# The norms, scales, shifts, column sums and stores around the two last FFNs move into the FFN stages

## The diff under test

- The stages n4 and r4 are gone. In the graph FFN, VectorE takes the statistics of the mixer rows during the first half; during the second half it normalizes them group by group, multiplies by the gain and adds them to x. Their shift rides on the second bias that the stage ao adds to x.
- The stage n7 is gone. In the second half of the graph FFN each group that is complete gets its statistics, its square root on ScalarE, its normalized rows on VectorE, its transposes on TensorE into two of the four hidden banks, and the copy to xt on ScalarE, which writes the column sums as well.
- The routing reads these sums instead of reducing all of xt, and it no longer adds the second bias to the rows: the expert FFN does so, group by group, in its first half.
- The stages n8 and r8 are gone. In the expert FFN GpSimd adds the shift to x, and in the second half VectorE finishes each group (statistics, normalized rows, gain, addition), which SyncE then stores.
- The loops over groups in both FFNs are written out instead of hardware loops, and n6 writes its rows to q instead of work. One more clear of the semaphores stands ahead of the routing.

The diff, without the allocations and without the parts of the expert FFN that equal the graph FFN's (weights, TensorE):

```diff
-def stage_ffn(nc, sh, name, parts, w1_of, w2_of, b1_of, function, weight_of, into):
...
+def stage_ffg(nc, sh, w1_of, w2_of, b1_of, mix_gain):
...
+        def blocks_of(q):
+            return range(FB) if q == 0 else (2, 3, 0, 1)
         with nc.Block() as block:
             @block.sync
             def _(sp):
+                for q in range(2):
+                    sp.dma_start(w1[:, q], w1_of(q)).then_inc(weights_in[q], 16)
+                    sp.dma_start(w2[:, q], w2_of(q)).then_inc(weights_in[q], 16)
+                    sp.dma_start(b1[:, q], b1_of(q)).then_inc(weights_in[q], 16)
+                sp.dma_start(gain[:, :], mix_gain.partition_broadcast(P)).then_inc(gain_in, 16)
             @block.tensor
             def _(pe):
+                def turn(g):
+                    pe.wait_ge(rows_ready, g + 1)
+                    for j in range(GROUPS[g][1]):
+                        for k in range(KB):
+                            last = pe.transpose(up[:, k, j * P:(j + 1) * P], sh.xn[:, g * GT + j, k * P:(k + 1) * P],
+                                                sh.ident[:, :])
+                    last.then_inc(turn_ready, 1)
+                for q in range(2):
+                    pe.wait_ge(weights_in[q], 48)
+                    for g, tiles in GROUPS:
+                        n = q * NGR + g
+                        for i, m in enumerate(blocks_of(q)):
+                            if q == 1 and g >= 2 and m == 0:
+                                pe.wait_ge(turn_kept, g - 1)
+                            for k in range(KB):
+                                last = pe.matmul(up[:, m, 0:tiles * P], w1[:, q, k, m * P:(m + 1) * P],
+                                                 sh.xt[:, k, g * GT * P:(g * GT + tiles) * P],
+                                                 start=(k == 0), stop=(k == KB - 1))
+                            last.then_inc(up_ready, 1)
+                        if n >= 1:
+                            pe.wait_ge(summed, n)
+                        for i, m in enumerate(blocks_of(q)):
+                            pe.wait_ge(hidden_ready, FB * n + i + 1)
+                            for j in range(tiles):
+                                last = pe.matmul(down[:, j, 0:D], hidden[:, m, j * P:(j + 1) * P], w2[:, q, m, :],
+                                                 start=(i == 0), stop=(i == FB - 1))
+                        last.then_inc(down_ready, 1)
+                        if q == 1 and g >= 1:
+                            turn(g - 1)
+                turn(NGR - 1)
             @block.scalar
             def _(act):
+                def root(g):
+                    act.wait_ge(var_ready, g + 1)
+                    t = slice(g * GT, g * GT + GROUPS[g][1])
+                    act.activation(std[:, 1, t], var[:, 1, t], ACT.Sqrt).then_inc(std_ready, 1)
+                def keep(g):
+                    act.wait_ge(turn_ready, g + 1)
+                    c = g * GT * P
+                    w = min(GROUPS[g][1] * P, N - c)
+                    for k in range(KB):
+                        last = act.activation(sh.xt[:, k, c:c + w], up[:, k, 0:w], ACT.Copy,
+                                              accum_out=sh.col_sums[:, k, g:g + 1])
+                        if w < GROUPS[g][1] * P:
+                            last = act.activation(sh.xt[:, k, c + w:NP], up[:, k, w:NP - c], ACT.Copy)
+                    last.then_inc(turn_kept, 1)
+                for q in range(2):
+                    for g, tiles in GROUPS:
+                        n = q * NGR + g
+                        if n >= 1:
+                            act.wait_ge(down_ready, n)
+                        for i, m in enumerate(blocks_of(q)):
+                            act.wait_ge(up_ready, FB * n + i + 1)
+                            act.activation(hidden[:, m, 0:tiles * P], up[:, m, 0:tiles * P], ACT.Gelu,
+                                           bias=b1[:, q, m:m + 1]).then_inc(hidden_ready, 1)
+                        if q == 1 and g >= 1:
+                            root(g - 1)
+                            keep(g - 1)
+                    if q == 0:
+                        act.wait_ge(mix_var, 1)
+                        act.activation(std[:, 0, :], var[:, 0, :], ACT.Sqrt).then_inc(mix_std, 1)
+                root(NGR - 1)
+                keep(NGR - 1)
             @block.vector
             def _(dve):
+                def measure(n, of, g):
+                    tiles = range(g * GT, g * GT + GROUPS[g][1])
+                    for t in tiles:
+                        dve.bn_stats(stats[:, n, t, :], of[:, t, :])
+                    dve.drain()
+                    for t in tiles:
+                        dve.bn_aggr(mean_var[:, n, t, :], stats[:, n, t, :])
+                    dve.drain()
+                def scale(n, t):
+                    dve.reciprocal(rstd[:, n, t], std[:, n, t])
+                    dve.drain()
+                def normed(n, to, of, t):
+                    return dve.tensor_scalar(to[:, t, :], of[:, t, :], mean_var[:, n, t, 0:1], rstd[:, n, t:t + 1],
+                                             ALU.subtract, ALU.mult)
+                def gather(q, g):
+                    dve.wait_ge(down_ready, q * NGR + g + 1)
+                    for j in range(GROUPS[g][1]):
+                        t = g * GT + j
+                        last = dve.scalar_tensor_tensor(out=sh.x[:, t, :], in0=down[:, j, 0:D], scalar=sh.beta[:, 0:1],
+                                                        in1=sh.x[:, t, :], op0=ALU.mult, op1=ALU.add)
+                    last.then_inc(summed, 1)
+                def finish(g):
+                    dve.wait_ge(std_ready, g + 1)
+                    scale(1, slice(g * GT, g * GT + GROUPS[g][1]))
+                    for t in range(g * GT, g * GT + GROUPS[g][1]):
+                        last = normed(1, sh.xn, sh.x, t)
+                    last.then_inc(rows_ready, 1)
+                for g, tiles in GROUPS:
+                    measure(0, sh.work, g)
+                    if g == NGR - 1:
+                        dve.tensor_scalar(var[:, 0, :], mean_var[:, 0, :, 1], EPS, None, ALU.add).then_inc(mix_var, 1)
+                    gather(0, g)
+                dve.wait_ge(gain_in, 16)
+                dve.wait_ge(mix_std, 1)
+                scale(0, slice(0, NT))
+                for g, tiles in GROUPS:
+                    a = slice(g * GT, g * GT + tiles)
+                    for t in range(g * GT, g * GT + tiles):
+                        normed(0, sh.work, sh.work, t)
+                    dve.drain()
+                    dve.tensor_tensor(sh.work[:, a, :], sh.work[:, a, :],
+                                      gain[:, :].unsqueeze(1).to_broadcast([P, tiles, D]), ALU.mult)
+                    if g >= 1:
+                        finish(g - 1)
+                    gather(1, g)
+                    dve.drain()
+                    dve.tensor_tensor(sh.x[:, a, :], sh.x[:, a, :], sh.work[:, a, :], ALU.add)
+                    dve.drain()
+                    measure(1, sh.x, g)
+                    dve.tensor_scalar(var[:, 1, a], mean_var[:, 1, a, 1], EPS, None, ALU.add).then_inc(var_ready, 1)
+                finish(NGR - 1)
...
+def stage_ffx(nc, sh, w1_of, w2_of, b1_of, gamma, beta, out):
...
+                for n, v in enumerate((gamma, beta)):
+                    sp.dma_start(affine[:, n, :], v.partition_broadcast(P)).then_inc(affine_in, 16)
+                for g, tiles in GROUPS:
+                    sp.wait_ge(added, g + 1)
+                    a, z = g * GT * P, min(N, (g * GT + tiles) * P)
+                    if z - a == tiles * P:
+                        sp.dma_start(out[a:z, :].rearrange("(t p) f -> p t f", p=P),
+                                     sh.x[:, g * GT:g * GT + tiles, :]).then_inc(stored, 16)
+                    else:
+                        sp.dma_start(out[a:z, :], sh.x[0:z - a, g * GT, :]).then_inc(stored, 16)
+                sp.wait_ge(stored, 16 * NGR)
...
+            @block.scalar
+            def _(act):
+                def root(g):
+                    act.wait_ge(var_ready, g + 1)
+                    t = slice(g * GT, g * GT + GROUPS[g][1])
+                    act.activation(std[:, t], var[:, t], ACT.Sqrt).then_inc(std_ready, 1)
+                for q in range(2):
+                    for g, tiles in GROUPS:
+                        n = q * NGR + g
+                        if n >= 1:
+                            act.wait_ge(down_ready, n)
+                        for m in range(FB):
+                            act.wait_ge(up_ready, FB * n + m + 1)
+                            act.activation(hidden[:, m, 0:tiles * P], up[:, m, 0:tiles * P], ACT.Gelu,
+                                           bias=b1[:, q, m:m + 1]).then_inc(hidden_ready, 1)
+                        if q == 1 and g >= 1:
+                            root(g - 1)
+                root(NGR - 1)
+            @block.gpsimd
+            def _(pool):
```

(140 more changed lines are left out.)

54 lines of the change are left out of this document (added).

## The computation

```python
# x: (3125, 256); xn = layernorm(x)
# graph branch, after the edge attention
g  = xn + alpha * attn_out                                  # attn_out = (...) @ Wo + bo
gn = layernorm(g, ln2_g, ln2_b)
g  = g + beta * (gelu(gn @ W1 + b1) @ W2 + b2)              # 256 -> 1024 -> 256
# mixer branch; m + ff is ready when the edge attention ends
m  = layernorm(m + ff, mix_ln2_g, mix_ln2_b)
x  = x + g + m
# last FFN: 8 experts of 512, the same 2 for every row
xn = layernorm(x)
logits = mean(xn, over rows) @ Wr + br                      # softmax, capacity, softmax, top 2
e, w   = top2(...)
y  = sum(w[i] * (gelu(xn @ W1[e[i]] + b1[e[i]]) @ W2[e[i]] + b2[e[i]]) for i in range(2))
x  = x + layernorm(y + xn, gamma, beta)
```

## Baseline

| | |
|---|---|
| time, median of 3 runs | 4178.6 us (4175.66 to 4182.76) |
| profiled execution: time | 4175.13 us |
| profiled execution: span | 4173.5 us |
| TensorE matmuls busy (PE) | 3092.1 us, 74% of the span |
| VectorE busy (DVE) | 2297.8 us, 55% |
| ScalarE busy (ACT) | 1688.2 us, 40% |
| GpSimd busy (POOL) | 1947.1 us, 47% |

### Profiler output for the unedited kernel

The page is one execution under the profiler, slowest core; times in us unless marked ns, Lnnn a source line. Parts: engine busy times, 40 slices in busy tenths (PEclk is TensorE's granted clock), DMA queues, the critical chain, the costliest instruction groups (busy, mean ns, idle before and its releaser), DMA issues. The chain is left out here.

```text
span 4173.5 us, 62571 instructions
## 1 busy us (share of the span) xinstructions
PE 3092.1 (74%) x13267; PEld 2399.9 (58%) x13268; DVE 2297.8 (55%) x5155; ACT 1688.2 (40%) x3836; POOL 1947.1 (47%) x1857
## 2 busy tenths in 40 slices
PE   2587777777777389418645999999999998369594
PEld 1466666666654168415424777777777776246362
DVE  5244343333445100243567999999999997821414
ACT  1333333333341023111214777777777775132221
POOL 2477777777730410310107676666666664300101
PEclk9777777777877589759867999999999999679797
DMA  5455555555510156422016777777777775100000
GB/s 156 153 144 142 144 146 143 142 142 145 146 48 1 57 185 211 138 94 76 0 36 202 213 219 216 212 216 219 216 216 215 214 220 155 39 20 0 21 0 33
DMA packets 347042, 552.78 MB, mean 132 GB/s; under 512 B 169815, under 2 KB 230755, under 8 KB 343093
## 3 DMA queue, kind: packets, MB, share of 16 engines
q0 software_dynamic: 114432, 353.45, 29.8%
q1 hardware_dynamic: 232289, 197.83, 16.5%
q10 hardware_dynamic: 260, 0.80, 0.1%
HBM read 489.26 MB, written 63.83 MB: 133 GB/s over the span
## 5 line engine op out<-in xcount | busy, mean ns | idle before, releaser
L2239 POOL DMA_INDIRECT store<-kv_d,flash_index x832 | 893.2, 1074 | 401.1 <-issue 227.3
L814 POOL DMA_INDIRECT agg_rows<-xn_d,agg_index x832 | 792.0, 952 | 321.0 <-issue 224.5
L839 ACT ACTIVATE agg_rows<-agg_rows,weight_of 128x256 f32<-128x256 f32 x832 | 368.4, 499 | 607.6 <-DMA agg_rows<-xn_d,agg_index 605.8
L989 PE MATMUL agg_sums<-agg_rows,agg_member 128*128 128x257 f32 x1664 | 512.0, 475 | 134.3 <-DVE agg_member L918 129.9
L989 PEld LDWEIGHTS agg_sums<-agg_rows,agg_member 128*128 128x128 f32 x1664 | 396.7, 244 | 231.3 <-issue 99.8
L925 DVE TENSOR_TENSOR acc<-acc,agg_sums 128x257 f32 x416 | 176.5, 424 | 587.8 <-PE agg_sums L989 500.5
L2264 PE MATMUL flash_query<-q,flash_mem_t 128*128 x1664 | 410.8, 390 | 50.3 <-DVE store L2472 40.0
L2277 PE MATMUL flash_sums<-store,flash_member 128*128 128x264 f32 x1664 | 424.1, 388 | 2.2 <-DVE store L2537 2.2
L2264 PEld LDWEIGHTS flash_query<-q,flash_mem_t 128*128 128x128 f32 x1664 | 311.9, 192 | 103.1 <-issue 62.5
L981 PE MATMUL agg_edge<-agg_we,agg_feats 65*128 65x32 f32 x1664 | 274.7, 335 | 112.2 <-DMA agg_feats<-in_ef_t_dram 112.2
L2277 PEld LDWEIGHTS flash_sums<-store,flash_member 128*128 128x128 f32 x1664 | 314.3, 191 | 60.0 <-issue 2.4
(11 more groups left out here) (409 smaller groups left out, 4756.4 us busy)
## 6 DMA issues: line engine op xcount, KB each, us to landing
expert_w<-in_L_ffn_W_dram SPq DMA_DIRECT2D x64, 512.0 KB, 4.5
agg_feats<-in_ef_t_dram SPq DMA_DIRECT2D x52, 512.0 KB, 6.9
flash_goal<-goal_d SPq DMA_DIRECT2D x52, 512.0 KB, 4.2
agg_rows<-xn_d,agg_index POOLq DMA_INDIRECT x832, 2.8
ep_d<-agg_ep SPq DMA_DIRECT2D x52, 256.0 KB, 3.1
store<-kv_d,flash_index POOLq DMA_INDIRECT x832, 4.3
flash_ep<-ep_d SPq DMA_DIRECT2D x416, 32.0 KB
flash_flags<-flags_d SPq DMA_DIRECT2D x416, 32.0 KB
```

The lines of the kernel that those rows point to most:

```text
L814: pool.indirect_dma_start(rows[:, q, 0:D], None, sh.xn_d, bass.IndirectOffsetOnAxis(ap=index[:, q:q + 1], axis=0)).then_inc(gathered[u], 16)
L839: act.activation(rows[:, q, 0:D], rows[:, q, 0:D], ACT.Copy, scale=sh.weight_of[:, bass.ds((UI * i + u) * SUBS + k, 1)]).then_inc(weighted, 1)
L989: last = pe.matmul(sums[:, u % 4, 0:W], member[:, u % WI * SUBS + k, :], rows[:, q, :], start=(k == 0), stop=(k == SUBS - 1))
L2239: pool.indirect_dma_start(ring[:, s, :], None, sh.kv_d, bass.IndirectOffsetOnAxis(ap=index[:, s:s + 1], axis=0)).then_inc(gathered[p][g], 16)
```

## Measured

| | before | after |
|---|---|---|
| time, median | 4178.52 us (4175.66 to 4182.76) | 4061.11 us (4058.89 to 4064.93) |
| span of the profiled execution | 4173.5 us | 4057.2 us |
| PE / DVE / ACT / POOL busy | 3092.1 / 2297.8 / 1688.2 / 1947.1 us | 3096.2 / 2274.9 / 1703.0 / 1908.2 us |

What follows compares the result with a forecast made beforehand. The prediction took TensorE to bound both FFNs, with the stages around them in series and TensorE idle or nearly so. Savings of 49 + 3 + 15 + 46 = 113 us gave 4066 us, range 4052 to 4082 us.

Steps and rivals of the forecast that it cites:

- Hidden work does not hold TensorE up: Both FFNs: moved vector work hides beside TensorE as long as it fits a group's period of about 14 us.
- Behind the expert FFN: From the last full group to the end: 64.6 us before, 46 us saved.
- The forecast tail of 19 us: Behind the expert FFN: the last groups' finish, addition and store, estimated at 19 us.
- Ahead of the attention output: Stages ahead of the attention output: 51.6 us go, less 2.5 us of queueing, 49 us saved.
- the wait of the attention output's loads: Attention output: its weights queue behind the rows being read back, put at 2.5 us.
- Graph FFN and its norm: Last full group to routing, 27 us before: a 16 us chain stays, transposes add some 8 us, 3 us saved.
- The transposes: Graph FFN: those of the first five groups lengthen TensorE's own work by some 8 us at full clock.
- The chain behind it: Between graph FFN and routing: statistics, root, rows, transposes and copy for the last five tiles, estimated at 16 us.
- Routing: Bias additions of 11.0 us go, the 6.66 us reduction becomes a weights wait, about 3.5 us saved: 15 us together.
- The rival: Both FFNs: merged chains make each of 28 groups wait 4.5 us, 126 us, so 4192 us; chance of slower 0.01.
- the upper end: FFNs: a milder stall, in the second halves alone, would give the range's upper end, 4082 us.
- the lower end: A shorter tail and a warmer TensorE clock in the attention output would give the range's lower end, 4052 us.

## Afterwards

### Why the prediction was right, and where its terms missed

The prediction was 4066 us, within 4052 to 4082; the kernel took 4061.1 us, 117 us less than before. The main cause is the one forecast: the row-wise work of serial stages ahead of, between and behind the FFNs, in which TensorE stood idle or nearly so, was moved into groups of matmuls in which VectorE had much slack (6.63 us busy of 50), and TensorE did not slow down for it.

- **Hidden work does not hold TensorE up: right.** In the second half of the expert FFN VectorE's busy time is 26.57 us of 50, and TensorE's 50.00 of 50 at full clock; a group takes 13.77 us, as before. In the second half of the graph FFN VectorE works 44.61 us of 72, and TensorE 72.00 of 72. With the mixer's stages put back as they were, the graph FFN's period stayed at 14.65 us, and from its first full group's add to its last one's it took 158.8 us with the mixer's work in it and without.
- **Behind the expert FFN, forecast 46 us: 48.2 us.** From the last full group's add to the end it was 64.6 us and is 16.5 us. With the same work begun only behind the last product it was 51.1 us. So 34.6 us were won by hiding VectorE's work and 13.6 us by its new form, with GpSimd's shift, which that kernel still hid. The forecast tail of 19 us was sized too long. Its passes of gain and addition take 1.23 us for four tiles, where the rows of the stages that it replaces (3.03 and 2.49 us for five tiles, with GpSimd's passes beside them) pointed to 2.0 to 2.4 us. The page of the kernel before had the better price, for a pass of the edge attention with the same size and two inputs:

```profile
L2465 DVE TENSOR_TENSOR store<-store,flash_ep 128x1024 f32<-128x1024 f32 x208 | 252.9, 1216 | 8.3 <-DMA flash_ep<-ep_d 8.3
```

- **Ahead of the attention output, forecast 49 us: 44.1 us.** The step that missed is the wait of the attention output's loads behind x and xn, 3.2 MB each, which are read back from DRAM at the end of the edge attention. It was put at 2.5 us; the stage grew by 7.0 us (65.1 to 72.1). With those loads issued ahead of the readbacks it was 67.4 us: 4.7 us are the queue behind 3.2 MB that land 10.7 us after their issue, and 2.3 us remain, of which 2.0 us are the later start of VectorE (8.0 us behind the first load's issue against 6.0). In two further kernels, which have the added load but a stage between the last readback and the loads, this stage took 67.3 and 67.7 us; how the 2.3 us divide between the load and the rest is not shown. The Trainium skill, "DMA: Bandwidth & Descriptors", section "Queues, rings and completion order", says that each DMA engine consumes the descriptors of one ring in order; the trace agrees, as loads issued from 1.1 us behind the readback released VectorE 2.9 us after the readback had landed.
- **Where these 44 us come from.** From the last readback to the attention output's first load it is 1.1 us in the changed kernel. With the two mixer stages put back as they were it was 52.7 us, and with the statistics, rows and gain as one stage of VectorE alone, the addition left in the FFN, 29.0 us. So at least 27.8 us are work hidden beside matmuls. Of the other 23.7 us, 12.45 us are the addition, which is now hidden too, in passes of 1.23 us; about 7.3 us are the gain (15.15 us before, 6 passes of 1.23 us and one of 0.43 us now), and about 3.8 us the wait for the rows of gain and shift.
- **Graph FFN and its norm, forecast 3 us: 11.4 us.** All its terms were sized too large. VectorE's work per group, put at 12 us, sums to 9.0 us in the rows; it fitted either way. The transposes were put at 8 us; they lengthen a group by 0.87 us (14.65 against 13.77 without them), and four groups' transposes lie ahead of the last full group's add: from the first full group's add to that one it is 158.8 us, against 155.4 us before and 155.3 us with the stage put back. The whole stretch from the first weights grew by only 2.6 us, as the first add comes 22.2 us behind the weights' issue instead of 23.0 us; it came after 21.0 to 22.2 us in the other kernels, and why it varies is not shown. The chain behind it was put at 16 us and is 13.2 us. With that stage put back on its own, and the routing's long reduction with it, the kernel took 11.4 us more, and the stretches concerned 14.2 us more.
- **Routing, forecast 15 us: 15.4 us.** The reduction of 6.66 us became one of 0.17 us and gave way to the wait for the routing's weights, as forecast: TensorE's first product there comes 3.0 us after the reduction's start instead of 7.1 us. The other 11 us are by the rows the bias additions, which moved into the expert FFN.
- **What cancels in the sum.** The misses were 5 us too much in one place and 12 us too little in the others: 113 us forecast against 120.4 us in the stretches that the change touches. The unchanged code ahead of the last readback ended 4.1 us later in this profile, and 1.5 to 3.2 us later in four of the other kernels with it. The profiled execution of the kernel before was a short one (4175.1 us against a median of 4178.5 us), which may be part of it; the cause is not shown. The later head brought the time nearer to the forecast, and that is luck: 120.4 us off the time before would have been 4058 us.
- **The rival and the bounds.** Merged chains that hold every group up by 4.5 us, and so 4192 us, did not come: no group is longer, other than by its transposes. Nor was there a stall in the second halves alone, the reason given for the upper end. Of the two reasons given for the lower end, the shorter tail came. A warmer clock in the attention output did not matter: from VectorE's first instruction on, the stage took 59.6 us at a mean granted clock of 0.81, against 59.1 us at 0.79 before.

The kernel still had some time in it: with the attention output's loads issued first it took 4053.5 us (ratio 0.9694, interval 0.9678 to 0.9711, overlapping that of 4061.1 us), and its stage was 4.7 us shorter.

### What to carry to other kernels

A row-wise stage next to a matmul stage can be hidden nearly whole if the matmul's groups leave the vector engine slack: compare the work per group with the group's period (here 9.0 us of 14.65), and then cost only the chain of the last group and what TensorE itself takes on. When a stage is removed, look at what its time had covered: here a readback of 3.2 MB, in whose queue the next stage's small loads then stood. Take a pass's price from rows in which GpSimd has no pass of its own beside it, or say that it is an upper bound.

### What was not expected of the hardware

A VectorE pass with two inputs in SBUF can take far longer while GpSimd runs a pass of its own. In the changed kernel's timeline the same addition of the bias to four tiles appears before and during GpSimd's shift:

```profile
3862.33 1.22 DVE L1919 TENSOR_TENSOR store<-store,b_row 128x1024 f32<-128x1024 f32 x1 [0.31 <-PEq L2961]
...
3873.83 14.28 POOL L1888 TENSOR_TENSOR store<-store,ffx_affine 128x1280 f32<-128x1280 f32 x5 [250.42 <-DMA ffx_affine<-in_L_ffn_beta_dram]
...
3887.07 2.12 DVE L1919 TENSOR_TENSOR store<-store,b_row 128x1024 f32<-128x1024 f32 x1
```

It takes 1.22 us alone and 2.12 us where GpSimd's last pass, which ends at 3888.11, covers its first half. In the attention output a single tile's pass takes 0.48 us, and 2.76 us when it meets GpSimd's (start and duration, changed kernel):

```profile
3579.18 0.48 DVE L2926 SCALAR_TENSOR_TENSOR store<-ao_out,ao_ab,store 128x256 f32<-128x256 f32 x1
...
3579.85 2.89 POOL L2901 TENSOR_TENSOR store<-store 128x1280 f32<-128x1280 f32 x1 [68.94 <-DVE store L2926]
...
3580.27 2.76 DVE L2926 SCALAR_TENSOR_TENSOR store<-ao_out,ao_ab,store 128x256 f32<-128x256 f32 x1
```

The Trainium skill, "SBUF — State Buffer", section "SBUF: two separate sides", says that such an operation and one of GpSimd that reads SBUF exclude each other by a lock on a shared port pair instead of sharing its bandwidth. The trace agrees: the tile's pass ends at 3583.03, 0.29 us after GpSimd's ends at 3582.74. Not all of GpSimd's work does this: in the edge attention of the kernel before, where GpSimd was busy issuing indirect loads for 60 to 70% of each slice, the 208 passes of VectorE over 128x1024 took 1.22 us in the mean. No run here took GpSimd away from the same VectorE passes and changed nothing else, so how much of the cheaper passes is this alone stays open.
